# Expert slots of a mixture-of-experts layer with the first weights as TensorE's stationary operand, copied to fixed places

## What was changed

In the product with w1 and w3 the weights become the stationary operand and the transposed rows the moving one. It is made in four matmuls of 128 moving columns in place of two of 256, and its result has the hidden units on the partitions. The transpose of the gated values, its copy by VectorE and the buffer hiddenT go away, and the slot's output product follows one slot behind in place of two. For expert slots ScalarE copies the expert's w1 and w3 (128 partitions x 512 values) from the address that the registers give into one of two fixed buffers; it loads those registers itself. The shared expert's weights are used in place. In the first 24 slots the hidden units now alternate between two banks.

```diff
@@ -255,7 +255,8 @@
 
         silu = sb("silu", [128, 2, HID])
         hidden = sb("hidden", [128, 2, HID])
-        hiddenT = sb("hiddenT", [128, 2, 128])
+
+        w13_now = sb("w13_now", [128, 2, KC, 2 * HID])
         rows = sb("rows", [128, DEEP, ROW])
         rowsT = sb("rowsT", [128, 2, D])
         scaled = sb("scaled", [128, DEEP, D])
@@ -300,7 +301,8 @@
         rows_in = [sem(f"rows_in{u}") for u in range(DEEP)]
         result_sent = [sem(f"result_sent{u}") for u in range(DEEP)]
         rowt_ready, rowT_copied, hid_ready, silu_ready = sem("rowt_ready"), sem("rowT_copied"), sem("hid_ready"), sem("silu_ready")
-        hidden_ready, hiddent_ready, hiddenT_copied = sem("hidden_ready"), sem("hiddent_ready"), sem("hiddenT_copied")
+        w13_copied = sem("w13_copied")
+        hidden_ready = sem("hidden_ready")
         y_ready, y_scaled, place_chain, place_ready = sem("y_ready"), sem("y_scaled"), sem("place_chain"), sem("place_ready")
         yc_in = [sem(f"yc_in{i}") for i in range(GATHERED)]
         pair_ready, choice_ready, total_ready = sem("pair_ready"), sem("choice_ready"), sem("total_ready")
@@ -334,10 +336,7 @@
             return work[:, 1 if j < TIGHT else j % 2, 0:D]
 
         def hid_place(j):
-            return mx[:, 0, 0:2 * HID] if j < TIGHT else ex[:, j % 2, 0:2 * HID]
-
-        def hiddent_place(j):
-            return mx[:, 1 if j < TIGHT else 0, 0:128]
+            return mx[:, j % 2, 0:2 * HID] if j < TIGHT else ex[:, j % 2, 0:2 * HID]
 
         def y_place(j):
             return pv[:, 1 if j < TIGHT else j % 2, 0:D]
@@ -525,7 +524,7 @@
 
                 if s == B:
                     if name == "rt" and k == 0:
-                        pe.wait_ge(hiddenT_copied, TIGHT)
+                        pe.wait_ge(hidden_ready, TIGHT)
                     if name == "rt" and k == 1:
                         pe.wait_ge(evac["rt"], KC * (B - 1) + 1)
                     if name == "rk":
@@ -826,23 +825,23 @@
                     for i in range(many):
                         expert[n + i] = pe.snap(expert_regs[first + i], min_val=0, max_val=NE - 1)
                 pe.wait_ge(rowT_copied, j + 1)
-                wait(pe, hidden_ready, j + 1 - before(j))
-                for c in range(KC):
-                    mm = pe.matmul(hid_place(j), rowsT[:, j % 2, 128 * c:128 * (c + 1)],
-                                   w13[:, c, bass.ds(expert[n], 1), :].rearrange("p a h -> p (a h)") if kind == "expert" else w13[:, c, 0, :],
-                                   start=(c == 0), stop=(c == KC - 1))
+                if kind == "expert":
+                    pe.wait_ge(w13_copied, n + 1)
+                wait(pe, hidden_ready, j - 1)
+
+                for i in range(2):
+                    units = slice(HID * i, HID * (i + 1))
+                    for c in range(KC):
+                        w = w13_now[:, n % 2, c, units] if kind == "expert" else w13[:, c, 0, units]
+                        mm = pe.matmul(hid_place(j)[:, units], w, rowsT[:, j % 2, 128 * c:128 * (c + 1)],
+                                       start=(c == 0), stop=(c == KC - 1))
                 mm.then_inc(hid_ready, 1)
-
-            def transpose_hidden(j):
-                pe.wait_ge(hidden_ready, j + 1)
-                wait(pe, hiddenT_copied, j)
-                pe.transpose(hiddent_place(j), hidden[:, j % 2, :], ident[:]).then_inc(hiddent_ready, 1)
 
             def expert_out(j):
                 kind, n = ORDER[j]
-                pe.wait_ge(hiddenT_copied, j + 1)
+                pe.wait_ge(hidden_ready, j + 1)
                 wait(pe, y_scaled, j + 1 - before(j))
-                pe.matmul(y_place(j), hiddenT[:, j % 2, :],
+                pe.matmul(y_place(j), hidden[:, j % 2, :],
                           w2[:, bass.ds(expert[n], 1), :].rearrange("p a d -> p (a d)") if kind == "expert" else w2[:, 0, :],
                           start=True, stop=True).then_inc(y_ready, 1)
 
@@ -851,9 +850,7 @@
                     transpose_rows(j + 1)
                 hidden_units(j)
                 if j >= 1:
-                    transpose_hidden(j - 1)
-                if j >= 2:
-                    expert_out(j - 2)
+                    expert_out(j - 1)
 
             steps(pe, step)
 
@@ -868,8 +865,6 @@
                     ranks(B)
                 if n in (8, 10, 12):
                     slots_table((n - 8) // 2, 1)
-            transpose_hidden(SLOTS - 1)
-            expert_out(SLOTS - 2)
             expert_out(SLOTS - 1)
 
 
@@ -1021,9 +1016,28 @@
                 wait(act, hid_ready, j - 1)
                 nc.scalar.activation(rowsT[:, j % 2, :], rowT_place(j), ACT.Copy).then_inc(rowT_copied, 1)
 
+            expert_regs = [act.alloc_register(f"weights{u}") for u in range(2 * DEEP)]
+            expert = {}
+
+            def copy_weights(j):
+                kind, n = ORDER[j]
+                if kind == "shared":
+                    return
+                if n % DEEP == 0:
+                    many, first = min(DEEP, EARLY + LATE - n), n % (2 * DEEP)
+                    act.wait_ge(table_ready, 2 if n < EARLY else 4)
+                    act.load(expert_regs[first:first + many], slot_expert_i[0:1, n:n + many])
+                    for i in range(many):
+                        expert[n + i] = act.snap(expert_regs[first + i], min_val=0, max_val=NE - 1)
+                if n >= 2:
+                    act.wait_ge(hid_ready, EXPERT_SLOTS[n - 2] + 1)
+                nc.scalar.activation(w13_now[:, n % 2], w13[:, :, bass.ds(expert[n], 1), :].rearrange("p c a h -> p c (a h)"),
+                                     ACT.Copy).then_inc(w13_copied, 1)
+
             def slot(j):
                 if j + 1 < SLOTS:
                     copy_rowsT(j + 1)
+                    copy_weights(j + 1)
                 act.wait_ge(hid_ready, j + 1)
                 wait(act, hidden_ready, j - 1)
                 if j < TIGHT:
@@ -1359,14 +1373,9 @@
                     dve.wait_ge(evac["tb"], 3 * late + 3)
                     nc.vector.tensor_scalar(slot_row_i[:, first:first + many], slot_row[:, 0:many], float(NE * REGION), None, ALU.min).then_inc(table_ready, 1)
 
-            def copy_hiddenT(j):
-                dve.wait_ge(hiddent_ready, j + 1)
-                wait(dve, y_ready, j - 1)
-                nc.vector.tensor_copy(hiddenT[:, j % 2, :], hiddent_place(j)).then_inc(hiddenT_copied, 1)
-
             def gated(j):
                 dve.wait_ge(silu_ready, j + 1)
-                wait(dve, hiddent_ready, j - 1)
+                wait(dve, y_ready, j - 1)
                 if j >= TIGHT:
                     nc.vector.tensor_tensor(hidden[:, j % 2, :], silu[:, j % 2, :], hid_place(j)[:, HID:2 * HID],
                                             ALU.mult).then_inc(hidden_ready, 1)
@@ -1404,11 +1413,9 @@
                 nc.vector.tensor_scalar(scaled[:, j % DEEP, :], y_place(j), factor[:, j % DEEP, 0:1], None, ALU.mult).then_inc(y_scaled, 1)
 
             def slot(j):
+                gated(j)
                 if j >= 1:
-                    copy_hiddenT(j - 1)
-                gated(j)
-                if j >= 2:
-                    scale(j - 2)
+                    scale(j - 1)
                 if j + 1 < SLOTS and ORDER[j + 1][0] == "expert":
                     places(j + 1)
 
@@ -1433,8 +1440,6 @@
                     nc.vector.tensor_copy(next_row_i[:], next_row[0:1, :]).then_inc(counted, 1)
                 if n in (8, 10, 12):
                     slots_table((n - 8) // 2, 1)
-            copy_hiddenT(SLOTS - 1)
-            scale(SLOTS - 2)
             scale(SLOTS - 1)
 
             def pairs(n):
```

## The program it belongs to

```python
def _L0_ffn_ref(x, gate_w, w1, w3, w2, sw1, sw3, sw2):   # DIM 256, HID 128, 16 experts, TOP_K 4
    ...
    probs = jax.nn.softmax(xf @ gate_w.T, axis=-1)
    top_w, top_idx = jax.lax.top_k(probs, TOP_K)
    top_w = top_w / jnp.sum(top_w, axis=-1, keepdims=True)
    combine = jnp.zeros((T, N_EXPERTS), dtype=xf.dtype).at[rows, top_idx].set(top_w)
    h1 = jnp.einsum('td,ehd->teh', xf, w1)
    h3 = jnp.einsum('td,ehd->teh', xf, w3)
    act = jax.nn.silu(h1) * h3
    eout = jnp.einsum('teh,edh->ted', act, w2)
    moe_out = jnp.einsum('ted,te->td', eout, combine)
    shared = jax.nn.silu(xf @ sw1.T) * (xf @ sw3.T) @ sw2.T
    return (moe_out + shared).reshape(bsz, seq_len, dim)
```

## The kernel as it stood

| what | value |
|---|---|
| median of 3 runs (lowest, highest) | 724.25 us (722.38, 724.37) |
| the profiled execution: its time, its span | 724.96 us, 723.2 us |
| busy in the span: PE, PEld, DVE | 601.4 us (83%), 434.0 us (60%), 512.8 us (71%) |
| busy in the span: ACT, POOL | 275.4 us (38%), 413.2 us (57%) |
| 560 to 600 us: PE, PEld | 40.00 us, 33.85 us |
| 560 to 600 us: DVE, ACT, POOL | 33.81 us, 16.16 us, 23.89 us |
| 560 to 600 us: granted TensorE clock | 1.00 of full speed |

### One profiled run, no edit

One profiled execution on the slowest core, in us unless ns is written; L12 is line 12 of the kernel. 1 busy time (PEld: TensorE's weight loads), 2 busy tenths in 40 slices (PEclk: granted clock), 3 DMA queues, 4 the chain that ended last, 5 costly groups with the idle time before them and its releaser, 6 DMA issues.

```text
span 723.2 us, 14242 instructions
## 1 busy us (share of the span) xinstructions
PE 601.4 (83%) x4020; PEld 434.0 (60%) x4020; DVE 512.8 (71%) x1844; ACT 275.4 (38%) x601; POOL 413.2 (57%) x643
## 2 busy tenths in 40 slices
PE   5857998998988889889988699988999999999000
PEld 4633655755656557557555466767788888888000
DVE  4356775785866857867867546587877888888495
ACT  1301354454453443544554345434344444443000
POOL 5320354544966948838758256545676666655375
PEclk9877999999999999999999889999999999999555
DMA  5263606628157165283389233435695555552695
GB/s 164 66 143 79 131 13 140 182 62 184 59 118 162 57 151 123 63 175 91 92 185 341 65 106 81 123 92 161 191 281 161 176 159 149 157 158 72 255 412 198
DMA packets 65500, 104.50 MB, mean 144 GB/s; under 512 B 13544, under 2 KB 52407, under 8 KB 65041
## 3 DMA queue, kind: packets, MB, share of 16 engines
q1 hardware_dynamic: 48673, 73.96, 38.8%
q0 software_dynamic: 11840, 24.98, 10.2%
q10 hardware_dynamic: 4912, 4.65, 2.1%
HBM read 60.21 MB, written 44.95 MB: 145 GB/s over the span
## 4 chain that ended last, share of the span: by engine, by line
PE 48%; DVE 15%; POOL 13%; issue 6%; ACT 3%; DMA 1%; SPq 0%; POOLq 0%; DVEq 0%
PE ex L831 13%; PE pv L845 7%; PE work L817 4%; PE pv L614 4%; POOL expert_rows L1511 4%; POOL total L1609 3%; PE mx L831 3%; PE work L650 3%; DVE nmax L1158 2%; PE mx L839 2%; POOL P L1522 2%; POOL rstd L1544 2%; PE work L630 1%; PE ex L600 1%; DVE nmax L1161 1%
## 5 line engine op out<-in xcount | busy, mean ns | idle before, releaser
L1595 POOL DMA_INDIRECT results<-scaled,place_i x108 | 105.4, 976 | 65.9 <-issue 50.6
L900 ACT ACTIVATE P<-ex 128x742 f32<-128x742 f32 x128 | 100.8, 787 | 45.0 <-PE ex L602 43.3
L1511 POOL DMA_INDIRECT expert_rows<-n,row_i x96 | 101.8, 1061 | 20.5 <-issue 19.9
L831 PE MATMUL ex<-w,rowsT 128*128 (+1 forms) x432 | 111.6, 381 | 1.0 <-ACT rowsT L1022 0.7
L1522 POOL TENSOR_SCALAR_AFFINE_SELECT P<-P 128x256 f32<-128x256 f32 x128 | 52.4, 409 | 65.2 <-ACT P L900 64.2
L1158 DVE TENSOR_REDUCE nmax<-mx 128x1 f32<-128x371 f32 x128 | 68.9, 538 | 21.2 <-PE mx L585 20.8
L845 PE MATMUL pv<-w,hiddenT 128*128 (+1 forms) x264 | 79.1, 382 | 0.2 <-DVE scaled L1404 0.2
L831 PEld LDWEIGHTS ex<-w,rowsT 128*128 128x128 f32 x432 | 73.7, 190 | 7.5 <-issue 1.7
L1022 ACT ACTIVATE rowsT<-work 128x256 f32<-128x256 f32 x132 | 50.6, 383 | 62.0 <-PE work L817 60.4
L1365 DVE COPY hiddenT<-mx 128x128 f32<-128x128 f32 x132 | 38.4, 291 | 45.1 <-PE mx L839 44.7
L1544 POOL TENSOR_TENSOR rstd<-mv,neg_half 128x1 f32<-128x1 f32 (+1 forms) x48 | 27.9, 581 | 60.2 <-DVE mv L1232 58.4
(11 more groups left out here) (207 smaller groups left out, 1312.6 us busy)
## 6 DMA issues: line engine op xcount, KB each, us to landing
rows<-expert_rows SPq DMA_DIRECT2D x108, 134.5 KB
yc<-results SPq DMA_DIRECT2D x24, 512.0 KB, 10.8
qk_scratch<-qkp SPq DMA_DIRECT2D x16, 576.0 KB, 4.1
Qs<-qk_scratch SPq DMA_DIRECT2D x96, 96.0 KB, 3.2
w<-w_in SPq DMA_DIRECT2D x3, 2176.0 KB
Ks<-qk_scratch SPq DMA_DIRECT2D x16, 288.0 KB, 4.8
Ks<-qk_scratch SPq DMA_DIRECT2D x16, 192.0 KB, 5.2
expert_rows<-n SPq DMA_DIRECT2D x24, 128.0 KB
```

Of the source, the lines that this page charges most:

```text
L831: mm = pe.matmul(hid_place(j), rowsT[:, j % 2, 128 * c:128 * (c + 1)], w13[:, c, bass.ds(expert[n], 1), :].rearrange("p a h -> p (a h)") i ...
L900: nc.scalar.activation(P[:, h % 8, :, :], ex[:, :, 0:T], ACT.Exp).then_inc(exp_done, 1)
L1511: nc.gpsimd.indirect_dma_start(out=expert_rows, out_offset=bass.IndirectOffsetOnAxis(ap=row_i[0:ROWS[t], n:n + 1], axis=0), in_=n2[0:ROWS[ ...
L1595: nc.gpsimd.indirect_dma_start(out=results, out_offset=bass.IndirectOffsetOnAxis(ap=place_i[:, u:u + 1], axis=0), in_=scaled[:, u, :], in_ ...
```

## Forecast, written ahead of the run

TensorE, busy without a gap, was taken to bound the 108 slots after attention. Gains of 12 and 3 us, less 2.5 for register loads and 3 for GpSimd, gave about 10 us less: 714 us, range 707 to 724.

## Measured

Faster: a run takes 1.4% less time than it did.

The changed kernel took 712.39 us (median of 4 runs, 712.04 to 714.20) against 723.32 us of the kernel before on the same chip (median of 4, 722.25 to 724.37). The ratio is 0.986, with a 95% interval of 0.984 to 0.988. That is 10.9 us less, where 714 us was forecast, in a range of 707 to 724 us.

What follows compares the result with a forecast made beforehand.

Steps and rivals of the forecast that it cites:

- TensorE sets the slot, and loses 0.11 us of transpose: 108 slots after attention: TensorE, busy without a gap, falls from 1.62 to about 1.51 us a slot, worth 12 us.
- Eight half matmuls of 128 columns take as long as four of 256: Hidden units on TensorE: eight steps of about 0.11 us with weight loads, the same 0.86 us as before.
- The weight copy fits into ScalarE's slot: ScalarE's added copy of 512 values takes about 0.6 us; with row copy and silu about 1.3 us, fitting closely.
- The register load on ScalarE costs 2 to 3 us in all: A register load in every eighth slot costs some tenths of a microsecond each, 2 to 3 us in all.
- GpSimd's backlog gives back 3 us: Some 24 slots with twelve late-row sends: GpSimd needs 46 us against TensorE's 36, eight buffers don't quite cover; 3 us lost.
- The first 24 slots gain 3 us by the bank and the shorter chain: First 24 slots: the second bank and the shorter chain save some 3 us.
- The slower side: 190 ns weight loads not hidden behind 128 columns: 0.15 us a step, slot 0.2 us longer, about 746 us; slower 0.12.

## Review

### Why the prediction was right about the time, and where its sum was not

The time lay 1.6 us under the forecast of 714 us, by the forecast mechanism, but several terms were mis-sized and one was not seen, so that it came this near is partly luck. A slot below is the work on 128 rows with one expert's weights; the first 24 of the 132 slots run beside the attention of the last batch.

The main cause of the 10.9 us (723.32 to 712.39 us) is twofold. One part is the second PSUM bank for the hidden units of the first 24 slots: with one bank alone put back, the kernel took 717.43 us in place of 712.39 us, and these slots 63.26 us in place of 59.16 us. The other is TensorE's shorter stream in the slots after attention: with its transpose alone put back there, the kernel took 721.82 us. Of these 9.4 us only 3.2 us are left as a gain in the traces (183.25 us before, 180.01 us after from ScalarE's copy of the 25th slot's rows to that of the last), since the new form of the slot costs time again: 0.03 us in each slot for the shorter matmuls, and the register loads and the slots that other work sets, both below. Some 2 us of the 10.9 us go with TensorE's granted clock, by estimate: three of the changed kernel's four executions had a mean of 0.941 to 0.944 and took 712.04 to 712.54 us, the fourth had 0.939 and took 714.20 us, and at like clocks the two kernels are about 9 us apart.

- **TensorE sets the slot, and loses 0.11 us of transpose: right.** A VectorE copy of the old size put back left the slot at 1.55 us, the transpose put back made it 1.66 us.
- **Eight half matmuls of 128 columns take as long as four of 256: nearly.** They took 0.89 us against 0.86 us, so a step is 0.111 us, and the 192 ns that a weight load is shown to last are hidden but for this. It is 0.03 us a slot, about 3 us of the forecast 12. The ordinary slot fell from 1.63 to 1.545 us, by 0.083 us. The Trainium skill (TensorE: Matmul & The Clock Gate, Back-to-back issue gap) says that weight load and matmul together set the distance of matmuls in a stream. The trace bears this out only faintly: a short matmul with its load took a little more than half of a long one, 0.111 against 0.5 x 0.217 us.
- **The weight copy fits into ScalarE's slot: right.** It took 624 ns, for an estimate of 0.6 us, and ordinary slots of 1.55 us don't wait for it.
- **The register load on ScalarE costs 2 to 3 us in all: right in size, with more behind it.** In the late slots every eighth took 1.85 us. With the weights copied from a fixed expert and no register loads, these slots were gone and the kernel took 710.20 us, 2.2 us less; one slot that waited for a row load took 1.2 us longer there, so that the loads cost about 3.4 us by estimate. The Trainium skill (DMA: Bandwidth & Descriptors, Latency and other measured facts) gives about 600 ns as the floor of such a load; here the median was 549 ns and the shortest 310 ns, so the measurement is lower.
- **GpSimd's backlog gives back 3 us: this step fell.** The forecast was that GpSimd's sends of results and of late rows would fall behind, so that a faster TensorE would wait for free buffers. VectorE's wait for results that hadn't landed (total, times and longest, in us) was 1.6 us before and 2.0 us after, 0.4 us more:

```profile
DVE factor L1392 <- DMA results<-scaled,place_i: 1.6, 3, 0.8
```

```profile
DVE factor L1401 <- DMA results<-scaled,place_i: 2.0, 1, 2.0
```

The stretch that was meant, from row copy 25 to 51, gained nothing all the same (50.97 and 51.12 us for 26 slots, where 26 x 0.083 is 2.2 us). Several slots there take 2.4 to 2.9 us in both kernels, with the routing of the last batch among them. In one of the changed kernel ScalarE's weight copy and then a table load of 1.28 us lie ahead of silu, and the output product, which now follows one slot behind in place of two, waits 0.55 us for the gated values:

```profile
476.20 0.62 ACT L1034 ACTIVATE w_now<-w 128x512 f32 x1
476.84 1.28 ACT L1046 ACT_TABLE_LOAD   x1
478.13 0.28 ACT L1046 ACTIVATE silu<-ex 128x128 f32<-128x128 f32 x1
...
478.87 0.69 PE L844 MATMUL pv<-w,hidden 128*128 x2 [0.55 <-DVE hidden L1380]
```

This slot took 2.39 us in place of 1.87 us before, but the next one 1.99 us in place of 2.46 us, so it doesn't account for the loss. How the 2.2 us divide over these slots stays open.

- **The first 24 slots gain 3 us by the bank and the shorter chain: right in kind, too small.** They gained 4.8 us, 63.92 to 59.16 us. With one bank put back they took 63.26 us, so the bank brought 4.1 us: a slot beside attention took 1.87 us in place of 2.23 us, as TensorE no longer waited for VectorE's gated product.
- **Not seen: the end and the start.** From the last row copy to the end it took 57.1 us in place of 58.1 us. The last slot's chain is shorter by a transpose and a copy; but this stretch took 56.6 to 57.4 us in four executions of kernels that differ from the changed one in single steps, so how much of the 1.0 us is the chain isn't shown. The start, up to the first exponential of attention, differed by 3.7 us in the two profiled executions, in work that is the same in both. The granted clock of the first 80 us was 0.87 in the changed kernel's and 0.83 in the other's, worth some 3 us at most by estimate.
- **The slower side** (weight loads that aren't hidden, 746 us) didn't come: a step of 0.15 us was needed for it, and 0.111 us was measured.

So the sum came out near the measurement by terms that offset each other. The forecast had 12 us for TensorE's shorter slot, 3 us for the first 24 slots, and took off 2.5 us for the register loads and 3 us for a backlog. The traces give 9.0 us for the shorter slot (108 x 0.083), 4.8 us for the first 24 and 1.0 us at the end; some 3.4 us go off for the register loads and 2.2 us in the slots that other work sets. That makes 9.2 us, where the stretches themselves sum to 9.0 us. The other 2 us of the measured 10.9 were in no term.

### What to carry to other kernels

Turning a product round so that its result comes out as the next product wants it removes a transpose and a copy, but ask also what the freed buffer lets you do: here the second bank, in a stage where TensorE waited for VectorE, brought at least as much net gain as the transpose. Price the half that gets worse too, more and shorter matmuls, and what the engine that takes over the addressing has to do in order, since a register load ahead of a copy is felt when that engine is idle for only 0.38 us of a slot. And where a stage has slots that other work sets, count only the slots that your engine sets.

### What the runs showed of the hardware

A weight load of 128x128 float32 in every half matmul of 128 columns was almost free: 0.111 us a step, with loads shown as 192 ns. A register load on ScalarE moved the next copy by 0.59 us (0.87 in place of 0.28 us behind the row copy) and TensorE by about 0.3 us. And the stretch ahead of the first exponential, the same work in all six profiled executions, took from 75.28 to 79.01 us, a spread of a third of the whole gain; the shortest was the execution with a granted clock of 0.87 over the first 80 us, and the other five had 0.83. Stretches of a trace have to be compared one by one before a difference of two spans is explained.
